# Three self-attentions of 64 features: scores in row halves of the array, projections of four batches at once

**Profile.** One profiled execution on the slowest core, in us unless ns is written; L12 is line 12 of the kernel. 1 busy time (PEld: TensorE's weight loads), 2 busy tenths in 40 slices (PEclk: granted clock), 3 DMA queues, 4 the chain that ended last, 5 costly groups with the idle time before them and its releaser, 6 DMA issues. The chain is left out here.

```text
span 8035.9 us, 196074 instructions
## 1 busy us (share of the span) xinstructions
PE 6907.0 (86%) x75245; PEld 4440.6 (55%) x75245; DVE 4616.6 (57%) x10909; ACT 3961.4 (49%) x9411; POOL 1286.6 (16%) x986
## 2 busy tenths in 40 slices
PE   8988999997999899999997987787669966777778
PEld 6864555564568555555554445554448844545542
DVE  5767888873456577777753335544437735544531
ACT  4655766662146456666652336632226624544541
POOL 1211111110012232332310002200002202111100
PEclk9988999998999899999998997798559977888896
DMA  0006555540000255555520000042110006656510
GB/s 22 0 33 164 155 165 150 163 130 19 0 11 0 86 141 137 150 144 137 150 66 27 0 6 0 0 168 85 45 42 0 0 2 199 188 174 187 174 35 11
DMA packets 281627, 676.26 MB, mean 84 GB/s; under 512 B 112473, under 2 KB 147798, under 8 KB 274094
## 3 DMA queue, kind: packets, MB, share of 16 engines
q1 hardware_dynamic: 281006, 667.38, 28.6%
HBM read 408.86 MB, written 242.88 MB: 81 GB/s over the span
## 5 line engine op out<-in xcount | busy, mean ns | idle before, releaser
L964 DVE CUSTOM_DVE_ANT_0 s4x_junk<-s4x_ps_ring,s4x_maskb 100x482 f32<-100x482 f32 (+1 forms) x1536 | 931.1, 656 | 377.6 <-PE s4x_ps_ring L697 359.4
L967 DVE TENSOR_REDUCE s1x_seg_max<-s1x_ps_ring 100x1 f32<-100x482 f32 (+1 forms) x1536 | 915.6, 652 | 236.1 <-PE s1x_ps_ring L697 211.8
L887 ACT ACTIVATE s4x_p<-s4x_ps_sc 128x800 f32<-128x800 f32 x768 | 641.3, 837 | 280.9 <-PE s4x_ps_sc L749 273.8
L967 DVE TENSOR_REDUCE s10x_seg_max<-s10x_ps_ring 100x1 f32<-100x482 f32 (+1 forms) x768 | 467.4, 654 | 475.8 <-PE s10x_ps_ring L697 466.5
L887 ACT ACTIVATE s1x_p<-s1x_ps_sc 128x800 f32<-128x800 f32 x768 | 629.7, 836 | 142.7 <-PE s1x_ps_sc L749 137.2
L697 PE MATMUL s1x_ps_ring<-s1x_kst,s1x_qmax 48*100 48x482 bf16 (+1 forms) x1536 | 445.1, 408 | 98.7 <-DVE s1x_seg_max L967 75.4
L697 PE MATMUL s4x_ps_ring<-s4x_kst,s4x_qmax 48*100 48x482 bf16 (+1 forms) x1536 | 375.4, 400 | 23.5 <-DMA s4x_kst<-k_parts 16.3
L741 PE MATMUL s4x_ps_sc<-s4x_maskbT,ident_bf 128*128 128x400 bf16 x1536 | 391.5, 336 | 0.0
L371 DVE TENSOR_TENSOR s5f_hid<-s5f_acted,s5f_ps_wt 128x400 f32<-128x400 f32 x288 | 164.0, 571 | 328.8 <-ACT s5f_acted L348 195.9
L767 PE MATMUL s1x_ps_zps<-s1x_p,s1x_v 128*32 128x100 f32 x12288 | 347.5, 254 | 0.0
L767 PE MATMUL s4x_ps_zps<-s4x_p,s4x_v 128*32 128x100 f32 x12288 | 343.1, 252 | 0.0
(11 more groups left out here) (670 smaller groups left out, 15020.7 us busy)
## 6 DMA issues: line engine op xcount, KB each, us to landing
k_parts<-s1x_k SPq DMA_DIRECT2D x192, 384.0 KB, 5.0
s1x_kst<-k_parts SPq DMA_DIRECT2D x256, 288.0 KB, 4.9
k_parts<-s4x_k SPq DMA_DIRECT2D x192, 384.0 KB, 5.2
s4x_kst<-k_parts SPq DMA_DIRECT2D x256, 288.0 KB, 5.0
k_parts<-s10x_k SPq DMA_DIRECT2D x192, 384.0 KB, 4.1
s10x_kst<-k_parts SPq DMA_DIRECT2D x64, 1152.0 KB, 7.4
s7xa_ctx<-in_ctx SPq DMA_DIRECT2D x32, 768.0 KB, 4.2
s1x_ctx<-in_ctxT SPq DMA_DIRECT2D x32, 722.0 KB, 4.8
```

What stands on the lines that cost most here:

```text
L887: nc.scalar.activation(p[g % NP][:, :, :], sc[g % 2][:, :, 0:4 * S], ACT.Exp, scale=scale).then_inc(exp_done, 1)
L964: nc.vector.tensor_tensor_reduce(junk[((3 * pair + sg) * X + x) % 2][:, 0:w], bank[0:S, 0:w], maskb[bj][:, at:at + w], 1.0, -3.0e38, ALU.a ...
L967: nc.vector.tensor_reduce(top, bank[0:S, 0:w], AX.X, ALU.max).then_inc(ring_dve, 1)
```

**Old kernel.**

| | before |
|---|---|
| time, median of 3 runs (lowest to highest) | 8031.06 us (8028.64 to 8045.36) |
| the profiled execution: time, span | 8037.81 us, 8035.9 us |
| TensorE busy over the span | 6907.0 us (86%) |
| VectorE, ScalarE, GpSimd busy | 4616.6, 3961.4, 1286.6 us |
| 2400 to 2600 us (layer 1 self-attention): TensorE, VectorE, ScalarE busy; granted clock | 200.00, 133.65, 125.76 us; 1.00 |
| 6200 to 6400 us (layer 3 self-attention): the same | 197.44, 146.00, 130.84 us; 1.00 |

**Computes.**

```python
q = jnp.einsum('hdk,bsd->bshk', W_Q, x) + b_Q
k = jnp.einsum('hdk,bsd->bshk', W_K, x) + b_K
v = jnp.einsum('hdk,bsd->bshk', W_V, x) + b_V
scores = jnp.einsum('bqhk,bphk->bhqp', q, k) / jnp.sqrt(jnp.asarray(D_HEAD, dtype=q.dtype))
scores = jnp.where(causal, scores, jnp.asarray(0.0, dtype=scores.dtype))
pattern = jax.nn.softmax(scores, axis=-1)
z = jnp.einsum('bhqp,bphk->bqhk', pattern, v)
attn_out = jnp.einsum('bqhk,hkd->bqd', z, W_O) + b_O
resid_mid = resid_pre + attn_out
```

**Modification.** A new function replaces the general one for the three stages. q and k are projected for four batches at once (400 columns) into two alternating sets of buffers, four projections in each batch for the next group. The keys are kept without zeros; the scores of each head are a matmul over 64 rows, the two heads of a pair in the lower and upper row half of the array and in two PSUM banks. The output product runs once per four batches, 400 columns at a time, two of its eight blocks per batch. The batches are written out without a hardware loop. A batch is worked in two halves of eight heads, and the order on each engine is changed accordingly. The fourth self-attention, of 8 features, keeps the old function.

```diff
--- before.py
+++ after.py
@@ -1404,6 +1404,301 @@
             add_out(B - 1)
 
 
+def wide_self_attention(nc, name, G, acc, src, wq, wk, wv, wo, bq, bk, bv, bo, mode, table):
+    H, d, PAIRS, inner = 16, 64, 8, 1024
+    scale = 1.0 / float(np.sqrt(d))
+    tabled = mode is not None
+
+    def next_keys(b):
+
+        if b < 0:
+            return [(kind, 0, p) for p in range(PAIRS) for kind in "qk"]
+        group = b // GB + 1
+        if group >= NG:
+            return []
+        u = b % GB * 4
+        return [("qk"[n % 2], group, n // 2) for n in range(u, u + 4)]
+
+    def next_values(b):
+        return [("v", b + 1, c) for c in range(2)] if b + 1 < B else []
+
+    order = [u for b in range(-1, B) for u in next_keys(b) + next_values(b)]
+    number = {u: n for n, u in enumerate(order)}
+
+    with Stage(nc, name) as st:
+        wq_sb, wk_sb, wv_sb = (st.sb(n, [128, inner]) for n in ("wq", "wk", "wv"))
+        wo_sb = st.sb("wo", [128, PAIRS, D])
+        bqk = st.sb("bqk", [128, 2, PAIRS])
+        bv_sb = st.sb("bv", [S, inner])
+        bo_sb = st.sb("bo", [128, 1])
+        tab = st.sb("tab", [S, 1, S]) if tabled else None
+        loads_qk = [(wq_sb[:, :], wq), (wk_sb[:, :], wk)]
+        loads_rest = [(wv_sb[:, :], wv), (wo_sb[:, :, :], wo)]
...
+        qT = [st.sb(f"qT{j}", [128, PAIRS, GT]) for j in range(2)]
+        kT = [st.sb(f"kT{j}", [128, PAIRS, GT]) for j in range(2)]
+        v = [st.sb(f"v{j}", [S, inner]) for j in range(2)]
...
+        unit_ps = [st.ps(f"unit{j}", [128, BANK]) for j in range(2)]
+        bps = [st.ps(f"b{j}", [128, BANK]) for j in range(4)]
+        zps = st.ps("z", [128, BANK])
+        ops = st.ps("o", [128, BANK])
...
+        @block.sync
+        def _(sp):
+            for dst, s in loads_qk:
+                sp.dma_start(dst, s).then_inc(qk_in, 16)
+            for dst, s in loads_rest:
+                sp.dma_start(dst, s).then_inc(rest_in, 16)
+
+        @block.tensor
+        def _(pe):
+            def project(u):
+                kind, at, c = u
+                after(pe, unit_read, number[u] - 1)
+                bank = unit_ps[number[u] % 2]
+                if kind == "v":
+                    m = nc.tensor.matmul(bank[0:S, :], src[:, at * S:(at + 1) * S], wv_sb[:, c * BANK:(c + 1) * BANK],
+                                         start=True, stop=True)
+                else:
+                    w = wq_sb if kind == "q" else wk_sb
+                    m = nc.tensor.matmul(bank[:, 0:GT], w[:, c * 128:(c + 1) * 128], src[:, at * GT:(at + 1) * GT],
+                                         start=True, stop=True)
+                m.then_inc(unit_full, 1)
+
+            def scores(b, half):
+                j = b // GB % 2
+                if b % GB == 0:
+                    pe.wait_ge(unit_read, number["k", b // GB, 4 * half + 3] + 1)
+                after(pe, prT_ready, 4 * (b - 1) + 2 * half + 2)
+                for n in range(4):
+                    for x in range(2):
+                        rows = slice(64 * x, 64 * x + 64)
+                        m = nc.tensor.matmul(bps[2 * half + x][0:S, n * S:(n + 1) * S], qT[j][rows, 4 * half + n, columns(b)],
+                                             kT[j][rows, 4 * half + n, columns(b)], start=True, stop=True)
+                m.then_inc(s_full, 1)
+
+            def turn(b, g):
+                pe.wait_ge(pr_ready, 4 * b + g + 1)
+                for n in range(4):
+                    m = nc.tensor.transpose(bps[g][0:S, n * S:(n + 1) * S], pr[:, 4 * g + n, :], G["ident"][0:S, 0:S])
+                m.then_inc(turned, 1)
+
+            def values(b, half):
+                if half == 0:
+                    pe.wait_ge(unit_read, number["v", b, 1] + 1)
+                after(pe, zT_ready, 2 * b + half)
+                pe.wait_ge(prT_ready, 4 * b + 2 * half + 2)
+                for n in range(4):
+                    for x in range(2):
+                        h = 8 * half + 2 * n + x
+                        m = nc.tensor.matmul(zps[64 * x:64 * x + 64, n * S:(n + 1) * S], v[b % 2][:, h * d:(h + 1) * d],
+                                             prT[:, 8 * half + 4 * x + n, :], start=True, stop=True)
+                m.then_inc(z_full, 1)
+
+            def project_out(group, parts):
+                if 0 in parts:
+                    pe.wait_ge(zT_ready, 2 * GB * (group + 1))
+                    after(pe, o_added, group)
+                for p in parts:
+                    m = nc.tensor.matmul(ops[:, 0:GT], wo_sb[:, p, :], zT[group % 2][:, p, :], start=(p == 0), stop=(p == PAIRS - 1))
+                if PAIRS - 1 in parts:
+                    m.then_inc(o_full, 1)
+
+            pe.wait_ge(qk_in, 16 * len(loads_qk))
+            for u in next_keys(-1):
+                project(u)
+            pe.wait_ge(rest_in, 16 * len(loads_rest))
+            for u in next_values(-1):
+                project(u)
+            scores(0, 0)
+            scores(0, 1)
+            for b in range(B):
+                units = next_keys(b)
+                turn(b, 0)
+                turn(b, 1)
+                for u in units[:2]:
+                    project(u)
+                if b + 1 < B:
+                    scores(b + 1, 0)
+                turn(b, 2)
+                turn(b, 3)
+                values(b, 0)
+                for u in units[2:]:
+                    project(u)
+                if b + 1 < B:
+                    scores(b + 1, 1)
+                values(b, 1)
+                if b >= GB:
+                    project_out(b // GB - 1, range(b % GB * 2, b % GB * 2 + 2))
+                for u in next_values(b):
+                    project(u)
+            project_out(NG - 1, range(PAIRS))
+
+        @block.gpsimd
+        def _(pool):
+            for b in range(B):
+                for g in range(4):
+                    pool.wait_ge(inv_ready, 4 * b + g + 1)
+                    nc.gpsimd.tensor_tensor(pr[:, heads(g), :], pr[:, heads(g), :],
+                                            inv[:, heads(g)].unsqueeze(2).to_broadcast([S, 4, S]), ALU.mult).then_inc(pr_ready, 1)
+
+        @block.scalar
+        def _(act):
+            def softmax(b, g):
+                act.wait_ge(low_ready, (4 * b + g + 1) * LOWS)
+                after(act, turned, 4 * (b - 1) + g + 1)
+                for n in range(4):
+                    h = 4 * g + n
+                    if tabled:
+                        e = nc.scalar.activation(pr[:, h, :], t[:, h, :], ACT.Exp, bias=low[:, h:h + 1], accum_out=tot[:, h:h + 1])
+                    else:
+                        e = nc.scalar.activation(pr[:, h, :], bps[g][0:S, n * S:(n + 1) * S], ACT.Exp, bias=low[:, h:h + 1],
+                                                 scale=scale, accum_out=tot[:, h:h + 1])
+                    e.then_inc(exp_done, 1)
+
+            def copy_turned(b, g):
+                act.wait_ge(turned, 4 * b + g + 1)
+                after(act, z_full, 2 * (b - 1) + g // 2 + 1)
+                nc.scalar.activation(prT[:, heads(g), :], bps[g][0:S, 0:4 * S].rearrange("p (h n) -> p h n", n=S),
+                                     ACT.Copy).then_inc(prT_ready, 1)
+
+            def copy_z(b, half):
+                act.wait_ge(z_full, 2 * b + half + 1)
+                after(act, o_full, b // GB - 1)
+                nc.scalar.activation(zT[b // GB % 2][:, 4 * half:4 * half + 4, columns(b)],
+                                     zps[:, 0:4 * S].rearrange("p (h n) -> p h n", n=S), ACT.Copy).then_inc(zT_ready, 1)
+
+            for g in range(4):
+                softmax(0, g)
+            for b in range(B):
+                for g in range(4):
+                    copy_turned(b, g)
+                if b + 1 < B:
+                    softmax(b + 1, 0)
+                    softmax(b + 1, 1)
+                copy_z(b, 0)
+                if b + 1 < B:
+                    softmax(b + 1, 2)
+                    softmax(b + 1, 3)
+                copy_z(b, 1)
+
+        @block.vector
+        def _(dve):
+            def read(u):
+                kind, at, c = u
+                bank = unit_ps[number[u] % 2]
+                dve.wait_ge(unit_full, number[u] + 1)
+                if kind == "v":
+                    after(dve, z_full, 2 * (at - 1))
+                    part = slice(c * BANK, (c + 1) * BANK)
+                    if bv is not None:
+                        m = nc.vector.tensor_tensor(v[at % 2][:, part], bank[0:S, :], bv_sb[:, part], ALU.add)
+                    else:
+                        m = nc.vector.tensor_copy(v[at % 2][:, part], bank[0:S, :])
+                else:
+                    after(dve, s_full, 2 * GB * (at - 1))
+                    dst = (qT if kind == "q" else kT)[at % 2][:, c, :]
+                    if bq is not None:
+                        n = 0 if kind == "q" else 1
+                        m = nc.vector.tensor_scalar(dst, bank[:, 0:GT], bqk[:, n, c:c + 1], None, ALU.add)
+                    else:
```

(118 more changed lines are left out.)

**After the run.** The kernel now needs 1.4% less time.

The changed kernel takes 7921.23 us (median of 4 runs, 7913.46 to 7928.78) where the kernel before takes 8031.57 us beside it: a ratio of 0.9859, 95% interval 0.9842 to 0.9876. That is 110 us less. The forecast was 206 us less, 7825 us, and its range ended at 7910 us.

What follows compares the result with a forecast made beforehand. TensorE bounds the changed stages at 13.1 us a batch, then the softmax loop at 11.0 us: 2.1 us over 96 batches save 202 us, with about 5 us per stage lost and regained; 7825 us, between 7740 and 7910.

Steps and rivals of the forecast that it cites:

- What the gain is made of: TensorE work in the three stages: about 2.5 us or somewhat more less per batch, leaving about 10.6 us.
- the forecast's side remark: Scores on TensorE: if only the row halves fail to overlap, the change still saves about 100 us.
- the loop of 11.0 us: Softmax loop, ScalarE's exponentials waiting for VectorE's maxima: about 11 us a batch, taken as 11.0 us.
- The last four batches: End of each stage, without projections: gives back about the 5 us that the larger first group costs.
- a falling clock: Softmax-loop waits thin TensorE's work, clock halves: some 14 us a batch, 8120 us; any slower end 0.04.
- The first group: Start of each stage: the larger first group of projections costs about 5 us per stage.
- One batch time for three stages: Batch time before the change: 13.1 us, from 1767 TensorE passes in 200 us at 116 a batch.
- the 202 us forecast within the stages: Saving over 96 batches of the three stages, at 2.1 us each: 202 us.

**Why the forecast had the direction right and the size wrong.**

The measured time is 7921 us, 110 us under the kernel before; 206 us were forecast.

**What the gain is made of: right, but a little too large.** The change was said to take 2.5 us per batch from TensorE, through overlapping row halves, projections of four batches and an output product of four batches, and to leave it 10.6 us. Start to start in the trace of layer 0, scores fell from 2.70 to 1.76 us a batch, q and k from 3.56 to 3.01 us, the output from 1.78 to 1.45 us; with transposes and values TensorE went from 13.2 to 11.1 us, 2.1 us less. The terms were taken from merged blocks, whose lengths (1.95 us for 16 passes of q) hold the tail of the last pass that the next block covers (1.78 us from block to block). The overlap is the part that carries the result: with both heads of a pair put on the same 64 rows, a block of scores went from 0.95 to 1.65 us and the kernel back to 8012 us, 0.15% under the kernel before. So the forecast's side remark, that about 100 us would be saved even if the row halves did not overlap, was wrong too: 12 us were, 8012 us beside 8024 us. The scores have twice the passes now, and one by one they take 3.2 us a batch where the wide ones took 2.70 us. The Trainium skill, "TensorEngine Tiling (Array Packing)", section "Tiling Modes", says that different tiles can load weights and multiply in parallel; the trace agrees, 0.95 us against 1.65 us for the same 16 passes.

**The step that failed: the loop of 11.0 us. One PSUM bank is freed too late.** The forecast put the loop through the softmax at 11.0 us a batch, with ScalarE waiting for VectorE's maxima as its slow place. That wait did shrink, from 52.1 to 17.1 us in 200 us, and was not the limit. The loop that the kernel runs in is another and takes 11.84 us (11.57 us in layer 1): both halves of the values go through one bank, the copy that frees it stands behind eight exponentials of the next batch on ScalarE, and TensorE idles before the second half, 56 us in the three stages. The diff showed this order, and the forecast did not follow the bank. With this one copy moved to VectorE the batch took 11.12 us and the kernel 7872 us, a ratio of 0.9816 against 0.9859; the stages became 41 us shorter. With the copy left on ScalarE but moved up four exponentials it was 11.18 us and 7884 us, so it is the place in the queue that costs. The 11.12 us that are left are TensorE's own blocks without idle time; that the forecast's 11.0 us came close to them, for a loop that did not bind, is luck. The Trainium skill, "TensorEngine Tiling (Array Packing)", section "Performance Considerations", says that tiling speeds up TensorE but not the emptying of PSUM; the trace agrees, the copy of z takes 0.50 us before the change and 0.49 us after it. What held TensorE up was not that length but the copy's wait for its turn.

**The last four batches: nothing came back.** They were said to give back about 5 us per stage, having no projections to do. In layer 0 they took 11.23, 12.87, 12.87 and 7.96 us, the last one short because no batch follows it. That is 2.4 us less than four full ones, and from the last values to the last sum, with the output product of four batches still to do, the stage takes 8.9 us where it took 5.9 us before. In each of the first three TensorE waits 2.19 us for the same copy. In the two long ones the granted clock falls as well: 0.8 us after the first of these waits begins a stretch of 4.9 us at 0.65, a mix of full and half speed (2.4 and 1.2 GHz), in which the output product and the v projections take 4.9 us instead of 3.2 us. The forecast had named a falling clock as the way to a slower end for the whole stage; it fell only at the two ends of one (0.50 from 94.6 to 101.3 us, while the softmax of the first batch runs, and here). With the copy on VectorE the four batches took 9.34, 10.79, 11.67 and 8.31 us, 4.4 us less than four of that kernel's full ones, close to what was forecast; how much of the difference is the clock and how much the wait was not separated.

**The first group: right in kind, too small.** The larger first group of projections was to cost 5 us per stage. In layer 0 the first scores come 16.5 us after the first projection, 8.5 us before the change, so 8.0 us; in the other two stages it is 8.5 and 7.5 us. Neither engine alone sets the pace: a pair of projections takes 1.66 us, as these rows of VectorE in the changed kernel show, with 0.63 us of work each and a wait of 0.27 us for TensorE, and TensorE's weight loads wait in turn until VectorE has read one of the two banks (8.3 us in 15 waits in this stage).

```profile
78.20 0.63 DVE L1630 TENSOR_SCALAR s0a_qT<-s0a_ps_unit,s0a_bqk 128x400 f32<-128x400 f32 x1
79.09 0.63 DVE L1630 TENSOR_SCALAR s0a_kT<-s0a_ps_unit,s0a_bqk 128x400 f32<-128x400 f32 x1 [0.27 <-PE s0a_ps_unit L1491]
79.86 0.63 DVE L1630 TENSOR_SCALAR s0a_qT<-s0a_ps_unit,s0a_bqk 128x400 f32<-128x400 f32 x1
```

**One batch time for three stages: evened out by luck.** The 13.1 us per batch were read in layer 0 and used for all three stages. Before the change the values products are 13.21 us apart in layers 0 and 3 and 12.83 us in layer 1. Over 96 batches that is 2 us less than 13.1 us each.

**The sum.** Of the 202 us forecast within the stages 90 came. About 72 of the missing 112 us are the time of a full batch, 11.84 us in layers 0 and 3 and 11.57 us in layer 1 where 11.0 us had been taken, and 2 us are the 13.1 us. The other 38 us lie at the ends of the stages, where the forecast let 5 us of cost and 5 us of gain cancel: what a stage takes beyond 32 full batches grew from 12.5, 9.0 and 12.8 us to 24.3, 24.1 and 24.0 us. The later first scores make 24 us of that; the remaining 14 us were not taken apart. The freed bank brings back 41 us: 31.7 us up to the last four batches and 14.6 us in these, less 5.4 us lost at the start and the end. It would bring more, but the wait for the last k projection then shows at seven new groups per stage, some 16 us by the intervals (11.98 and 11.86 us instead of 11.12). The stages' earlier starts, 13 us, were not forecast and work the other way.

**What to carry to other kernels.**

When a change takes work from the busiest engine, follow every PSUM bank round once: who fills it, who empties it, and behind what that copy stands in its engine's queue. A copy of half a microsecond behind three microseconds of other work holds the bank for all of it, and here another place in the queue was enough to end the wait. For the sum itself, take durations from the start of one block to the start of the next, not from merged lengths, and count the ends of a stage apart from its full batches.

**What was not expected of the hardware.**

Single fp32 products with 64 rows that stay in one row half take 0.10 us per pass (1.65 us for 16, 100 columns), about what a 100-row transpose takes (0.85 to 0.90 us for 8). In these runs fewer rows alone show no saving; it comes when the halves alternate (0.95 us for the same 16 passes).

Before the scores that follow a 400-column projection, the weight load stands idle 0.57 us in the changed kernel, for which the profile mostly gives no releaser ("issue"). TensorE itself shows no idle time there: the k projection, from 310.48, runs for 0.83 us, and the scores start at 311.25. No run here isolates what the gap costs.

A wait of 2.19 us in a stretch where TensorE was busy 3.49 of 5.70 us was followed by a granted clock of 0.65, a mix of the levels of 2.4 and 1.2 GHz, while the wait of 0.65 us in every full batch left it at 1.00. The length of one wait does not tell it: with the copy on VectorE, TensorE waited 2.13 us before the scores at 428.61 and the clock stayed at 1.00; only after the second such wait, at 439.39, did it fall (0.77 from 438.0 to 444.0 us).
